# Four attention-and-feed-forward layers on one core: gathers one to a slot, two gather buffers, two copies on another engine, and one step moved

## The chip, the cores and the metric

The kernel runs on 1 core of one Trainium2 chip. The time is in device microseconds (us) of that core, taken as the median of repeated executions. One execution was also recorded by the hardware profiler; all rows below are from it. The engines are called as the profile calls them: PE (TensorE, the matrix engine; PEld is its weight load), DVE (VectorE), ACT (ScalarE), POOL (GpSimd) and SP (SyncE, which issues most DMAs). PS is PSUM, where PE writes.

## The reference, cut to what matters

Four layers of cross-attention plus feed-forward, with a residual sum after each. `x` is 8 batches of 256 rows of 256; the context is 77 rows a batch; 16 heads of 16.

```python
x = x + xattn0(layernorm(x), ctx, ctx, mask, bias)   # stage a0
x = x + timemix(layernorm(x))                        # f0
x = x + gelu_mlp(layernorm(x), ctx, ctx)             # m1
x = x + moe_top2(layernorm(x), 8 experts)            # r1 (routing), e1 (experts)
x = x + xattn2(layernorm(x), ctx, ctx, causal mask)  # a2: no query, key or value weights
x = x + shared(layernorm(x)) + moe_top1(...)         # r2, s2 (shared expert), e2 (experts)
x = x + xattn3(layernorm(x), ctx, ctx)               # a3: scores that are exactly 0 are masked
x = x + int8_linear(layernorm(x))                    # q3
```

A mixture-of-experts layer sends each row of `x` to one or two of 8 experts. Its outputs are therefore scattered over a buffer in device memory (`ys1` for e1, `ys2` for e2), and the stage that follows has to fetch the rows back by index before it adds them to `x`.

## The kernel before

Everything lives on chip; the stages run one after the other, and each ends with a wait of all engines for each other (`end_stage`). Each engine has a program of its own, executed strictly in order, and the programs meet by semaphores.

The three attention stages (a0, a2, a3) are one function, `attention(stage)`, written once for each engine. The work is cut into 32 units: a batch has UNITS = 4 of them (2 groups of 8 heads by 2 tiles of 128 rows). A loop over slots `s` runs on every engine, and in slot `s` each engine does its own steps of several units: scores of unit s, the transposes of unit s-2, the values of unit s-3. For one unit the steps are:

1. PE multiplies queries by keys into PS (`scores`, L1349). DVE adds the bias into `SC` (L951; in a3 ACT first makes a scaled copy, L725, and DVE does L947), and takes the maximum of each head (L955). POOL subtracts it (L538, the *shift*). ACT takes the exponential (L736).
2. DVE sums and inverts (L963, L965, `rs`). POOL makes two small copies: `LB` (128x104, L523: the columns of a pair of heads that don't fit in 128) and `rsx` (128x128, L525: the inverse sums spread over 16 columns each).
3. PE transposes the exponentials, `LB` and `rsx` into PS (L1358 to L1360, it waits for `rsx_ready`). ACT moves the result to `PT` (L750). PE multiplies by the values (L1370, L1372), and DVE scales (L974).

Once per batch come the out-projection on PE (L1293), the residual sum on DVE (L873), the row statistics (L880, L885), the reciprocal deviations on POOL (`deviations`, L473 to L484), the normalised rows on ACT (L695), their transposes on PE (L1271) and ACT's copy to `XT` (L702).

a2 and a3 have one more thing per batch, the rows of the experts: POOL issues indirect DMAs (`gather`, L501; each of them brings 128 rows of 256 f32, a2 needs 4 for a batch because each row has two experts, a3 needs 2), DVE adds them into `X` (`add_gathered`, L929 in a2, L932 in a3), and the sum is normalised and transposed as above. Functions give the slot in which each step of batch b stands: the gather 4b-8, the add 4b-6, the deviations 4b-5, the transposes 4b-4. So the loop begins at slot -8. There is one buffer for the gathered rows (`YG[stage]`, in `WE`), and the gather of batch b waits for `gathered_used`, that is for the add of batch b-1.

Before a3 the keys and values of the last layer are computed (`keys` L1278, `two_values` L1285), and the values are spread into block form by `value_blocks` (PE L1314, DVE L912 and L914). DVE then casts the int8 weights (L1230).

## Time and profile before

| | |
|---|---|
| time, median of 3 runs | 1257.38 us (1251.98 to 1260.51) |
| the profiled execution | 1259.21 us, of which the span from first to last instruction is 1257.5 us |
| busy: PE, DVE, ACT, POOL | 950.5 us (76%), 580.4 (46%), 399.7 (32%), 417.5 (33%) |
| mean granted PE clock | 0.826 of full speed |
| a2, from its first gather to its last copy to `XT` | 533.0 to 732.9 us |
| a3, from the first PE matmul of the keys | from 995.3 us |

How to read it: the shares of busy time are means over stages that differ, so they don't say what a stage waits for. For that a stage is cut out by its times, and one looks at which engine stood idle there and which instruction ended the wait. The PE clock has two levels, full (2.4 GHz, 1.00) and half (1.2 GHz, 0.50); a value between is a mix of both over the stretch.

### The profile page before, as it was taken

What the parts mean: (1) busy time and instruction counts of PE and PEld (TensorE: products, weight loads), DVE (VectorE), ACT (ScalarE), POOL (GpSimd) and SP (SyncE); (2) the same over time, 40 slices, a digit from 0 to 9 for tenths busy, and PEclk for the clock granted to TensorE, in tenths of its full rate; (3) what the DMA queues carried; (4) which work ended last, traced back from release to release, by engine and by line L of the source; (5) the groups of instructions that cost most, each with busy time, mean ns of one, the idle gap of its engine ahead of it and who ended that gap; (6) DMA issues with size and microseconds to landing.
All of it is one profiled execution on the core that took longest, in us unless ns stands there. A gap on an engine that the chain in (4) does not pass through costs nothing. (4 is left out here: it accounts for less than half of the span.)

```text
span 1257.5 us, 17575 instructions
## 1 busy us (share of the span) xinstructions
PE 950.5 (76%) x4999; PEld 638.8 (51%) x5000; DVE 580.4 (46%) x1233; ACT 399.7 (32%) x740; POOL 417.5 (33%) x802
## 2 busy tenths in 40 slices
PE   7688849674279999817677759997999967777832
PEld 5466537541157777614455515664666644555520
DVE  4688726554132222246677632221121146666727
ACT  4355423221013332213344512221222224455510
POOL 5556635330740000056656502110000035544413
PEclk9799869976569999955767968998999977776865
DMA  5870010000221212138100020002111100000001
GB/s 160 284 252 1 1 43 4 2 7 1 92 72 59 66 60 65 61 102 319 34 17 18 1 101 26 25 17 63 51 42 47 44 17 12 15 9 10 1 0 67
DMA packets 60176, 71.16 MB, mean 57 GB/s; under 512 B 8171, under 2 KB 51923, under 8 KB 60115
## 3 DMA queue, kind: packets, MB, share of 16 engines
q1 hardware_dynamic: 55507, 57.81, 13.9%
q0 software_dynamic: 4608, 12.59, 3.0%
q8 instruction: 32, 0.52, 0.2%
q14 instruction: 29, 0.24, 0.1%
HBM read 45.73 MB, written 24.64 MB: 56 GB/s over the span
## 5 line engine op out<-in xcount | busy, mean ns | idle before, releaser
L1527 PE MATMUL PS<-WE,tmp 128*128 x496 | 184.5, 515 | 0.0
L1178 DVE TENSOR_TENSOR tmp<-PS,tmp 128x352 f32<-128x352 f32 (+1 forms) x78 | 47.4, 608 | 259.7 <-ACT tmp L837 259.7
L501 POOL DMA_INDIRECT WE<-ys,slot_u x48 | 47.2, 982 | 345.7 <-DMA ys<-tmp 333.8
L538 POOL TENSOR_TENSOR tmp<-tmp,small 128x616 f32<-128x616 f32 x96 | 116.7, 1216 | 113.5 <-DVE small L955 113.1
L750 ACT ACTIVATE tmp<-PS 128x768 f32<-128x768 f32 x96 | 77.9, 811 | 172.2 <-PE PS L1360 171.5
L1527 PEld LDWEIGHTS PS<-WE,tmp 128*128 128x128 f32 x496 | 91.0, 193 | 59.6 <-issue 35.3
L1358 PE MATMUL PS<-ident,tmp 128*128 128x128 f32 x384 | 73.8, 325 | 56.7 <-POOL rsx L525 56.3
L837 ACT ACTIVATE tmp<-PS 128x352 f32<-128x352 f32 (+1 forms) x78 | 41.4, 531 | 218.0 <-PE PS L1527 218.0
L1547 PE MATMUL PS<-WE,tmp 128*128 (+1 forms) x418 | 101.0, 380 | 2.1 <-DVE tmp L1190 2.1
L1271 PE MATMUL PS<-ident,XN 128*128 128x128 f32 x240 | 49.6, 343 | 68.1 <-ACT XN L695 54.1
L1358 PEld LDWEIGHTS PS<-ident,tmp 128*128 128x128 f32 x384 | 53.2, 166 | 76.1 <-POOL rsx L525 69.6
L1293 PE MATMUL PS<-W,tmp 128*128 128x256 f32 x320 | 87.0, 424 | 3.6 <-ACT XT L702 2.3
L630 POOL DMA_INDIRECT xs<-tmp,slot_u x48 | 46.6, 971 | 122.8 <-DVE tmp L1165 113.0
L1370 PE MATMUL PS<-tmp,VL 128*128 128x128 f32 x192 | 55.6, 378 | 38.3 <-ACT tmp L750 31.3
L955 DVE TENSOR_REDUCE small<-tmp 128x8 f32<-128x616 f32 x96 | 76.3, 795 | 10.0 <-issue 1.4
L1547 PEld LDWEIGHTS PS<-WE,tmp 128*128 128x128 f32 (+1 forms) x418 | 74.7, 190 | 10.9 <-issue 3.4
L963 DVE TENSOR_REDUCE small<-tmp 128x8 f32<-128x616 f32 x96 | 75.0, 781 | 6.3 <-issue 2.7
L1271 PEld LDWEIGHTS PS<-ident,XN 128*128 128x128 f32 x240 | 33.2, 173 | 86.9 <-issue 77.4
L1293 PEld LDWEIGHTS PS<-W,tmp 128*128 128x128 f32 x320 | 65.4, 212 | 19.5 <-issue 10.2
L736 ACT ACTIVATE tmp<-tmp 128x616 f32<-128x616 f32 x96 | 68.3, 712 | 20.7 <-POOL tmp L538 20.3
L695 ACT ACTIVATE XN<-X,SHIFTS,RSTDS 128x256 f32<-128x256 f32 x88 | 47.7, 592 | 72.9 <-POOL SHIFTS L484 72.9
L951 DVE TENSOR_TENSOR tmp<-PS,tmp 128x616 f32<-128x616 f32 x64 | 50.2, 785 | 40.2 <-PE PS L1349 40.2
(200 smaller groups left out, 1618.8 us busy)
## 6 DMA issues: line engine op xcount, KB each, us to landing
tmp<-xs SPq DMA_DIRECT2D x62, 128.0 KB, 2.0
ys<-tmp SPq DMA_DIRECT2D x62, 128.0 KB, 1.7
xs<-WE SPq DMA_DIRECT2D x4, 1536.0 KB, 9.5
WE<-in_L_w SPq DMA_DIRECT2D x16, 352.0 KB
WE<-in_L_rgT SPq DMA_DIRECT2D x8, 512.0 KB
WE<-in_L_ruT SPq DMA_DIRECT2D x8, 512.0 KB
WE<-in_L_rdT SPq DMA_DIRECT2D x8, 512.0 KB
X<-in_x SPq DMA_DIRECT2D x8, 256.0 KB, 6.9
```

The source lines that it names most:

```text
L538: pool.tensor_tensor(sc, sc, spread(mx[:, q], SK), ALU.add).then_inc(shifted, 1)
L736: act.activation(SC[:, k % 4], SC[:, k % 4], ACT.Exp, scale=FAR if stage == "a3" else 1.0).then_inc(exp_done, 1)
L750: act.activation(PT[:, u % 4], PT_PSUM, ACT.Copy).then_inc(pt_ready, 1)
L951: dve.tensor_tensor(sc.rearrange("p (c h k) -> p c h k", c=CHUNKS, k=SK), S_PSUM.rearrange("p c (h k) -> p c h k", k=SK), bias, ALU.add).t ...
L955: dve.tensor_reduce(mx[:, k % 2], sc.rearrange("p (h k) -> p h k", h=HG), AX.X, ALU.max, negate=True).then_inc(max_ready, 1)
L963: dve.tensor_reduce(sm[:, q], SC[:, k % 4].rearrange("p (h k) -> p h k", k=SK), AX.X, ALU.add)
L1271: last = pe.transpose(PS[:, BANK_X, g * S + t * P:g * S + (t + 1) * P], src[:, t, g * P:(g + 1) * P], ident[:, :])
L1293: last = pe.matmul(PS[:, bank, t * D:(t + 1) * D], left[:, c, t * P:(t + 1) * P], right[:, c], start=c == 0, stop=c == G - 1)
L1358: pe.transpose(PT_PSUM[:, c * P:(c + 1) * P], p[:, c * PAIR:c * PAIR + P], ident[:, :])
L1370: pe.matmul(PS[:, BANK_OT, cols], VL[:, b * G + g], p[:, CHUNKS * P:(CHUNKS + 1) * P], start=True, stop=False)
L1527: last = pe.matmul(PS[:, 2 * q + k, 0:F], XS[:, q, c], w, start=c == 0, stop=c == G - 1)
L1547: last = pe.matmul(PS[:, 6, 0:D], HT[0:n, q, c], w, start=c == 0, stop=c == chunks - 1)
```

## The change

- Gathers: `gather_slot` now takes the tile t and the choice k, and each indirect DMA has a slot of its own: 4b-11 to 4b-8 in a2, 4b-11 and 4b-9 in a3. It stands at the end of POOL's slot, behind the shift, where before all of them stood at the start of slot 4b-8. The loop begins at slot -11.
- Two gather buffers, used by even and odd batches (in a2 the second lies in the space of `QT`, which a2 doesn't use; in a3 in `WE`). A gather now waits for the add of batch b-2. The DMAs of the two buffers count on two semaphores.
- In a2, ACT makes the copies to `LB` and `rsx`, after the exponential of its slot. In a0 and a3 POOL still does.
- In a3, `value_blocks` stands in slot 0 on PE and DVE, where before it stood ahead of the loop. So the rows of the first batch (and, on DVE, of the second) come ahead of it.

```diff
-        YG = dict(a2=WE[:, (E - 1) * EW:(E - 1) * EW + 2 * T * D].rearrange("p (t k d) -> p t k d", k=2, d=D),
-                  a3=WE[:, EW:EW + T * D].rearrange("p (t k d) -> p t k d", k=1, d=D))
+        YG = dict(a2=(WE[:, (E - 1) * EW:(E - 1) * EW + 2 * T * D], QTf[:, 0:2 * T * D]),
+                  a3=(WE[:, EW:EW + T * D], WE[:, EW + T * D:EW + 2 * T * D]))
...
-        def gather_slot(b):
+        def gather_slot(b, t, k, K):
-            return UNITS * b - 8
+            return UNITS * b - 11 + t * 2 + k * (2 // K)
...
-            def gather(stage, b):
+            def gathers(stage, s):
                 fed = FED_FROM[stage]
-                after(pool, gathered_used, FED[stage] + b if b else 0)
-                for t in range(T):
-                    for k in range(TOPK[fed]):
...
+                            if gather_slot(b, t, k, K) == s:
+                                after(pool, gathered_used, FED[stage] + b - 1 if b >= 2 else 0)
+                                pool.indirect_dma_start(
+                                    YG[stage][b % 2][:, t, k], None, a[BUFS[fed][1]][:, :],
...
             def attention(stage):                                   # POOL
-                    bg = batch_at(gather_slot, s)
-                    if bg is not None and stage in FED_FROM:
-                        gather(stage, bg)
...
-                    if 2 <= s < NU + 2:
+                    if 2 <= s < NU + 2 and stage != "a2":
...
+                    if stage in FED_FROM:
+                        gathers(stage, s)
...
                         act.activation(SC[:, k % 4], SC[:, k % 4], ACT.Exp, scale=FAR if stage == "a3" else 1.0).then_inc(exp_done, 1)
+                    if 2 <= s < NU + 2 and stage == "a2":           # ACT
...
+                        after(act, pt_psum, u - 1 if k >= 2 else 0)
+                        act.wait_ge(exp_done, u + 1)
...
+                        act.activation(LB[:, q].rearrange("p (c i) -> p c i", i=LEFT), left, ACT.Copy)
+                        act.wait_ge(rsum_ready, u + 1)
+                        act.activation(rsx[:, q].rearrange("p (h d) -> p h d", d=DH), spread(rs[:, q], DH), ACT.Copy).then_inc(rsx_ready, 1)
...
                 for s in slots_of(stage):                           # DVE
+                    if s == 0 and stage == "a3":
+                        for i in range(B // 2):
+                            value_blocks(2, i)
...
                 for s in slots_of(stage):                           # PE
+                    if s == 0 and stage == "a3":
+                        for i in range(B // 2):
+                            pe.wait_ge(v_ready, B // 2 + i + 1)
+                            value_blocks(2, i)
                     if s == 0 and stage != "a2":
                         queries(0)
+                    if s == 0 and stage == "a3":
+                        pe.wait_ge(blocks_ready, 12)
```

The first place is POOL's order in the middle of a2, around the gathers of one batch. L538 is the shift, L523 and L525 are the two copies, L501 a gather.

```order
L538 TENSOR_TENSOR tmp<-tmp,small 128x616 [waits max_ready]
L501 DMA WE<-ys,slot_u 128x256 [waits gathered_used]
L501 DMA WE<-ys,slot_u 128x256 x3
L523 COPY LB<-tmp 128x104 [waits pt_psum,exp_done]
L525 COPY rsx<-small 128x128 [waits rsum_ready]
L538 TENSOR_TENSOR tmp<-tmp,small 128x616 [waits max_ready]
```

After the change, the same stretch (L540 is the shift, L505 a gather, `tmp` and `WE` are the two buffers, L474 to L485 the deviations, L531 the added out-projection bias):

```order
L540 TENSOR_TENSOR tmp<-tmp,small 128x616 [waits max_ready]
L505 DMA tmp<-ys,slot_u 128x256 [waits gathered_used]
L540 TENSOR_TENSOR tmp<-tmp,small 128x616 [waits max_ready]
L505 DMA WE<-ys,slot_u 128x256 [waits gathered_used]
L540 TENSOR_TENSOR tmp<-tmp,small 128x616 [waits max_ready]
L505 DMA WE<-ys,slot_u 128x256 [waits gathered_used]
L474 COPY MEANS<-mv 128x2 [waits stats_ready,rstd_ready,shift_ready]
L475 TENSOR_TENSOR negmean<-mv,minus 128x2
L476 TENSOR_TENSOR veps<-mv,epsv 128x2
L478 TENSOR_TENSOR RSTDS<-veps,halfpow 128x2 [waits veps_ready]
L485 TENSOR_TENSOR SHIFTS<-negmean,RSTDS 128x2 [waits rstd_ready]
L531 TENSOR_TENSOR X<-X,rows 128x512 [waits xn_ready]
```

Four gathers in a row, ahead of the copies that PE waits for, have become one behind each shift, and the copies are gone from POOL.

The second place is ACT's order in a2: L736 is the exponential, L750 the copy to `PT`, L702 the copy to `XT`, L695 the normalised rows.

```order
L736 ACTIVATE tmp<-tmp 128x616 [waits shifted]
L702 ACTIVATE XT<-PS 128x2x256 [waits xt_psum]
L750 ACTIVATE tmp<-PS 128x768 [waits ot_ready,pt_psum]
L736 ACTIVATE tmp<-tmp 128x616 [waits shifted]
L750 ACTIVATE tmp<-PS 128x768 [waits ot_ready,pt_psum]
```

After (L740, L706, L763 are the same three):

```order
L740 ACTIVATE tmp<-tmp 128x616 [waits shifted]
L747 ACTIVATE LB<-tmp 128x104 [waits exp_done,pt_psum]
L749 ACTIVATE rsx<-small 128x128 [waits rsum_ready]
L706 ACTIVATE XT<-PS 128x2x256 [waits xt_psum]
L763 ACTIVATE tmp<-PS 128x768 [waits ot_ready,pt_psum]
L740 ACTIVATE tmp<-tmp 128x616 [waits shifted]
```

Each of ACT's slots has two more instructions between the exponential and the copies that wait for PE.

The third place is PE at the start of a3: L1314 are the value blocks, L1271 the transposes of the first batch's rows, L1301 the first queries, L1349 the first scores.

```order
L1314 MATMUL PS<-WE,firstrows 128x256 [waits blocks_ready,v_ready]
L1314 MATMUL PS<-WE,firstrows 128x256
L1314 MATMUL PS<-WE,leftrows 128x256 x2
L1271 MATMUL PS<-ident,XN 128x128 [waits xn_ready,kt_ready,blocks_ready]
L1271 MATMUL PS<-ident,XN 128x128 x3
L1301 MATMUL PS<-XT,W 128x256 [waits xt_ready]
L1301 MATMUL PS<-XT,W 128x256 x3
L1349 MATMUL PS<-KBD,tmp 128x154 [waits q_ready]
```

After (L1285 are the transposes, L1328 the value blocks, L1315 the queries, L1363 the scores):

```order
L1285 MATMUL PS<-ident,XN 128x128 [waits xn_ready,kt_ready]
L1285 MATMUL PS<-ident,XN 128x128 x3
L1328 MATMUL PS<-WE,firstrows 128x256 [waits v_ready]
...
L1328 MATMUL PS<-WE,leftrows 128x256 x2
L1315 MATMUL PS<-XT,W 128x256 [waits xt_ready]
L1315 MATMUL PS<-XT,W 128x256 x3
L1363 MATMUL PS<-KBD,tmp 128x154 [waits q_ready,blocks_ready]
```

The transposes of the first rows have moved ahead of the value blocks, which now stand between them and the queries. On DVE the blocks have moved behind the adds and statistics of the first two batches in the same way.

## Rows read from the trace of the kernel before

**Rows 1.** Windows of a2: busy us per engine (instructions), PE clock, DMA share, GB/s.
```profile
601.73:623.80 22.07, 14.92 (x112) 9.91 (x112) 15.53 (x31) 8.82 (x14) 14.49 (x28) 0.73 0.08 25
667.94:685.93 17.99, 17.00 (x104) 11.88 (x108) 11.98 (x23) 7.23 (x12) 10.61 (x24) 0.57 0.03 9
685.93:700.21 14.28, 11.29 (x116) 8.02 (x117) 12.01 (x24) 9.10 (x14) 9.31 (x18) 1.00 0.01 1
```
**Rows 2.** Waits in a2, 601.73 to 689.97: total us, times, longest.
```profile
PE PS L1358 <- POOL rsx L525: 19.6, 7, 4.4
```
**Rows 3.** Timeline of POOL in a2: start, us, instruction, idle before and what ended it.
```profile
574.64 1.04 POOL L501 DMA_INDIRECT WE<-ys,slot_u  x1 [0.16 <-issue]
...
623.80 0.29 POOL L525 COPY rsx<-small 128x128 f32<-128x128 f32 x1
...
662.92 1.04 POOL L501 DMA_INDIRECT WE<-ys,slot_u  x1
...
667.94 0.29 POOL L525 COPY rsx<-small 128x128 f32<-128x128 f32 x1
...
685.93 0.30 POOL L525 COPY rsx<-small 128x128 f32<-128x128 f32 x1 [0.90 <-DVE small L965]
```
**Rows 4.** Groups by line, POOL and ACT, 601.73 to 623.80: busy us, mean ns, idle before.
```profile
L501 POOL DMA_INDIRECT WE<-ys,slot_u x4 | 3.9, 972 | 1.1 <-issue 1.1
...
L695 ACT ACTIVATE XN<-X,SHIFTS,RSTDS 128x256 f32<-128x256 f32 x4 | 2.2, 589 | 0.0
```
**Rows 5.** Groups by line and shape, ACT, whole span: the nearest to the new copies.
```profile
L812 ACT ACTIVATE PR<-LG 128x128 f32<-128x128 f32 x1 | 0.3, 309 | 3.9 <-DVEq L1109 3.9
```
**Rows 6.** Timeline of one slot late in a2, after the last gather.
```profile
692.96 0.72 ACT L736 ACTIVATE tmp<-tmp 128x616 f32<-128x616 f32 x1
...
693.63 0.60 PE L1358 MATMUL PS<-ident,tmp 128*128 128x128 f32 x4
```
**Rows 7.** Timeline of the start of a2.
```profile
551.46 1.83 DVE L929 SCALAR_TENSOR_TENSOR X<-WE,gate,X 128x256 f32<-128x256 f32 x4 [8.58 <-DMA WE<-ys,slot_u]
...
561.18 2.39 POOL L538 TENSOR_TENSOR tmp<-tmp,small 128x616 f32<-128x616 f32 x2
...
566.52 2.21 DVE L929 SCALAR_TENSOR_TENSOR X<-WE,gate,X 128x256 f32<-128x256 f32 x4 [0.72 <-DMA WE<-ys,slot_u]
```
**Rows 8.** DMA issues of 544 to 552 and of 574 to 592: median us to landing.
```profile
WE<-ys,slot_u POOLq DMA_INDIRECT x4, 2.7
...
WE<-ys,slot_u POOLq DMA_INDIRECT x4, 5.7
```
**Rows 9.** All adds of a2: ns min/median/max, first and last start.
```profile
L929 DVE SCALAR_TENSOR_TENSOR X<-WE,gate,X x32: 471/481/1156, 539.9 to 678.6; 128x256 f32<-128x256 f32 x32
```
**Rows 10.** Timeline of the start of a3.
```profile
1006.67 0.69 DVE L905 COPY WE<-PS 77x512 f32<-77x512 f32 x1 [1.04 <-PE PS L1285]
...
1014.78 0.42 DVE L1230 CAST WE<-WE 128x512 bf16<-128x512 int8 x1
...
1020.53 1.09 PE L1271 MATMUL PS<-ident,XN 128*128 128x128 f32 x4 [6.99 <-ACT XN L695]
...
1022.40 3.75 PE L1301 MATMUL PS<-XT,W 128*128 128x256 f32 x8 [0.78 <-ACT XT L702]
1023.47 0.76 DVE L932 TENSOR_TENSOR X<-X,WE 128x256 f32<-128x256 f32 x2 [6.00 <-DMA WE<-ys,slot_u]
...
1029.05 0.90 PE L1349 MATMUL PS<-KBD,tmp 32*128 32x154 f32 x8 [2.90 <-ACT tmp L715]
```
**Rows 11.** Chain that ended last, start of a3: start, us, piece.
```profile
1006.63 6.92 PE PS L1314 x32
```
**Rows 12.** The same chain at the start of e2, PE's first matmuls after idling.
```profile
858.50 4.67 PE PS L1527 x8
...
863.38 3.44 PE PS L1527 x8
```
**Rows 13.** Timeline of a3: PE behind the gathers of one batch.
```profile
1069.75 1.11 PE L1358 MATMUL PS<-ident,tmp 128*128 128x128 f32 x4 [0.29 <-POOL rsx L525]
```

More of the change, by code:

```diff
@@ L160, in build @@
         XR, YO, XD = (f.rearrange("p (u d) -> p u d", d=D) for f in (XRf, YOf, XDf))
-        YG = dict(a2=WE[:, (E - 1) * EW:(E - 1) * EW + 2 * T * D].rearrange("p (t k d) -> p t k d", k=2, d=D),
-                  a3=WE[:, EW:EW + T * D].rearrange("p (t k d) -> p t k d", k=1, d=D))
+        YG = dict(a2=(WE[:, (E - 1) * EW:(E - 1) * EW + 2 * T * D], QTf[:, 0:2 * T * D]),
+                  a3=(WE[:, EW:EW + T * D], WE[:, EW + T * D:EW + 2 * T * D]))
+        YG = {stage: [f.rearrange("p (t k d) -> p t k d", t=T, d=D) for f in pair] for stage, pair in YG.items()}
         shared_w = [W[:, 2 * k:2 * k + 2].rearrange("p a g d -> p (a g d)") for k in range(2)]
@@ L219, in build @@
         xt2_psum = sem("xt2_psum")
-        gathered = sem("gathered"); gathered_used = sem("gathered_used")
+        gathered = [sem(f"gathered{i}") for i in range(2)]; gathered_used = sem("gathered_used")
         tri_ready = sem("tri_ready")
@@ L281, in slots_of @@
         def slots_of(stage):
-            return range(gather_slot(0) if stage in FED_FROM else 0, transpose_slot(B - 1) + 1)
+            return range(gather_slot(0, 0, 0, 1) if stage in FED_FROM else 0, transpose_slot(B - 1) + 1)
         def norm_order(stage):
@@ L303, in build @@
         FED = dict(a2=0, a3=B)
-        GATHERED = dict(a2=0, a3=16 * TOPK["e1"] * NT)
+        GATHERED = dict(a2=0, a3=16 * TOPK["e1"] * NT // 2)
         def end_stage(engine, name):
@@ L493, in context_keys @@
                 last.then_inc(kbd_ready, 1)
-            def gather(stage, b):
+            def gathers(stage, s):
                 fed = FED_FROM[stage]
-                after(pool, gathered_used, FED[stage] + b if b else 0)
-                for t in range(T):
-                    for k in range(TOPK[fed]):
-                        pool.indirect_dma_start(YG[stage][:, t, k], None, a[BUFS[fed][1]][:, :],
-                                                bass.IndirectOffsetOnAxis(ap=slot_u[:, k, b * T + t:b * T + t + 1], axis=0)
-                                                ).then_inc(gathered, 16)
+                K = TOPK[fed]
+                for b in range(B):
+                    for t in range(T):
+                        for k in range(K):
+                            if gather_slot(b, t, k, K) == s:
+                                after(pool, gathered_used, FED[stage] + b - 1 if b >= 2 else 0)
+                                pool.indirect_dma_start(
+                                    YG[stage][b % 2][:, t, k], None, a[BUFS[fed][1]][:, :],
+                                    bass.IndirectOffsetOnAxis(ap=slot_u[:, k, b * T + t:b * T + t + 1], axis=0)
+                                ).then_inc(gathered[b % 2], 16)
             def attention(stage):
@@ L736, in attention @@
                         act.activation(SC[:, k % 4], SC[:, k % 4], ACT.Exp, scale=FAR if stage == "a3" else 1.0).then_inc(exp_done, 1)
+                    if 2 <= s < NU + 2 and stage == "a2":
+                        k = s - 2
+                        u, q = u0 + k, k % 2
+                        after(act, pt_psum, u - 1 if k >= 2 else 0)
+                        act.wait_ge(exp_done, u + 1)
+                        left = SC[:, k % 4].rearrange("p (c n) -> p c n", n=PAIR)[:, :, P:PAIR]
+                        act.activation(LB[:, q].rearrange("p (c i) -> p c i", i=LEFT), left, ACT.Copy)
+                        act.wait_ge(rsum_ready, u + 1)
+                        act.activation(rsx[:, q].rearrange("p (h d) -> p h d", d=DH), spread(rs[:, q], DH), ACT.Copy).then_inc(rsx_ready, 1)
                     bq = batch_at(queries_slot, s)
@@ L920, in add_gathered @@
                 K = TOPK[FED_FROM[stage]]
-                dve.wait_ge(gathered, GATHERED[stage] + 16 * K * T * (b + 1))
+                dve.wait_ge(gathered[b % 2], GATHERED[stage] + 16 * K * T * (b // 2 + 1))
                 dve.drain()
@@ L926, in add_gathered @@
                     for t in range(T):
-                        x, y = X[:, b * T + t], YG[stage][:, t, k]
+                        x, y = X[:, b * T + t], YG[stage][b % 2][:, t, k]
                         if stage == "a2":
@@ L1226, in _ @@
                 values_evacuate(4, i, False)
-            for i in range(B // 2):
-                value_blocks(2, i)
             dve.wait_ge(last_loaded, 16 * 3)
@@ L1575, in _ @@
             pe.wait_ge(kt_ready, 2 * G)
-            for i in range(B // 2):
-                pe.wait_ge(v_ready, B // 2 + i + 1)
-                value_blocks(2, i)
-            pe.wait_ge(blocks_ready, 12)
             attention("a3")
```

## The prediction

> **What bounds the kernel now.** The shares of the whole span name no engine, so I cut out the stages that the change touches, and read a2 first in windows of one batch, from one `rsx` copy to the one four units later. A batch with a gather in it takes 22.07 us, and no engine is full in that time: DVE is busy 15.53, PE 14.92, POOL 14.49, at a granted clock of 0.73. A batch after the last gather (it has also no add and no second normalisation) takes 14.28 at a clock of 1.00 [rows 1]. So a batch with gathers must lose time to a wait. The view of the waits names it: PE stands still before its transposes until POOL has written `rsx`, up to 4.4 us at once, seven times in four batches, 19.6 us in all [rows 2]. The timeline of POOL shows what POOL did then: the four gathers stand in a row ahead of the copies, at 0.97 us each and 0.28 between them, so 5.0 us [rows 4]. The `rsx` copy at 667.94 comes just behind such a burst that began at 662.92. Behind the long idle time PE also runs at half clock: of the 17.99 us that follow the last burst, PE is busy 17.00 at a clock of 0.57 [rows 1, 3].
>
> How often: there are five bursts between the first scores and the last, the first at 574.64 and the last at 662.92; from 623.80 to 667.94 two periods take 44.14, that is 22.07 each [rows 3].
>
> **The change part by part.** The sum is made against the profiled execution: a span of 1257.5 us, 1259.21 with what lies around it, which is 1.83 above the median of 1257.38.
>
> *The burst in a2.* Spread over four slots, each gather stands behind a shift, and the next work of POOL is a shift again, after a maximum that DVE delivers no sooner than one slot later. POOL has room for this: 14.49 of busy time per batch, less the copies (4 pairs; `rsx` takes 0.29 [rows 3], `LB` counted the same, so 0.58 a pair), is some 12.2 in a period of 17 or more. What is late next is DVE. Its work of a batch is 15.53 [rows 1]; the batch at full clock shows 14.28 - 12.01 = 2.27 of gaps and waits beside its work, so a batch with gathers should take 15.53 + 2.27 = 17.8 us; I take 17.7, since some of the gaps are covered by the longer add. From below it is bounded by DVE's work with half of these gaps, 16.6. From above it is bounded by the last period in the row, 17.99, plus what it left out: in that window DVE did 23 of its 31 instructions, because it had worked ahead during the burst, and PE at 0.57 was the bound. I put that end at 19.5. At 17.7 each of five periods loses 22.07 - 17.7 = 4.4, together 21.9; the period from 667.94 to 685.93 goes from 17.99 to 17.7, another 0.3. Sum -22.2, between -12 and -28.
>
> The gather also comes later within its batch: its last DMA is issued at the end of slot 4b-8, the add stands at the end of slot 4b-6. Between them lie two slots of DVE, over 6 us (two of three times 3 us at least); a landing takes 2.7 us, and 5.7 while the expert weights are loaded, at 574 to 592 [rows 8]. So the add doesn't wait, except for about 0.5 us in the one or two batches under the load; I leave that in the range. The semaphores for the second buffer wait for the add of batch b-2, which is long past, so nothing queues up on POOL behind them.
>
> *The start of a2.* Before, the gathers of batch 1 waited for the add of batch 0 and stood behind its deviations, and the add of batch 1 at 551.46 had waited 8.58 us for them. With two buffers two of the four go out behind those of batch 0, and only two follow the deviations: the add comes two gathers of 0.97 + 0.28 sooner, 2.5. The next burst of four stood ahead of the first shift at 561.18; after the change one gather does, so 3.7 less for the first shift on top of the 2.5, but the second shift needs the second scores and gains only some 3.5. The add of batch 2 at 566.52 has its last gather issued about 4 us sooner, under the load [rows 7, 8]. I take -3.6; from -1.5 (only the first wait) to -5.5.
>
> *The copies on ACT.* The nearest ACT row, 128x128, takes 0.309 us [rows 5]; two of them at most 0.62, against POOL's 0.58, so the work itself costs nothing. What changes is the order: on POOL they ran beside ACT's exponential, now they queue behind it. Queued behind them on ACT are the copies to `XT` and `PT`; who waits is PE with its transposes. In a slot without gathers the exponential ran from 692.96 to 693.68, PE began to transpose at 693.63 [rows 6]; with the copies on ACT that would be 693.68 + 0.62 = 694.3, 0.67 later. In slots where PE has an out-projection or DVE's sums come late the delay is covered. I count 0.5 per batch for the 9 slots without gathers at the end (2.25 batches), +1.1; between 0 and 2.5 (every slot but the covered ones). In the batches with gathers DVE's add makes slots longer than ACT's chain, and I count nothing beyond the bounds above.
>
> *The value blocks of a3.* On DVE they lay between the last values (end 1007.36) and the cast at 1014.78: with them gone the cast, the add and the normalisation of batch 0 come 7.4 us sooner. Batch 1 gains more, since one of its two gathers no longer waits for anything and the other only for the deviations of batch 0: its add stood at 1023.47 after a wait of 6.00. But PE still has to do the blocks, now between the transposes of batch 0 (1020.53 less 7.4, so 1013.1 to 1014.2) and the queries. They took 6.92 [rows 10, 11], right behind other matmuls; now PE idles 6.5 us before, and it comes back at half clock, as it does in the row at 1020.53, where four transposes take 1.09. The nearest row for the price of that is the start of e2, where the first eight matmuls took 4.67 and the next 3.44, 1.23 more [rows 12]; the transposes take part of it, the blocks are longer, I take +2.0. So the blocks end at 1014.2 + 8.9 = 1023.1, the queries take about 2.0 at full clock (3.75 at half [rows 10]), ACT's copy 0.6 with its hops, and the first scores come at about 1026 where they came at 1029.05: -3.0. If PE is at full clock from the start, -5; if it stays at half through the blocks and queries, 13.8 + 3.75 make 1032.5, +3.5.
>
> *The gathers of a3* are off the path: PE waits 0.29 us behind a burst [rows 13], and I count 0.
>
> Sum: -22.2 - 3.6 + 1.1 - 3.0 = -27.7 us. The span would be 1229.8; on the median, 1257.38 - 27.7 = 1229.7, and I say 1230.
>
> **A rule against it.** An add in a2 has four instructions; the median is 0.481 us, the longest 1.156, each of them beside a shift on POOL, so a collision costs 0.68 [rows 9]. The Trainium skill, "SBUF — State Buffer", section "Who interferes with whom", says that a DVE instruction with two SBUF inputs contends with a GpSimd instruction that reads SBUF, and that the later one is blocked until the first has ended. The shift agrees with it; no row here shows a gather beside an add.
>
> **The rivals.**
> *Adds that meet gathers.* Now a gather (0.97) stands behind the shift in the very slot of the add. If one holds the other up as the shift does, DVE loses 0.7 to 1.0 more in each of six batches, 5 us in all: 1235. For it speaks the longest add; against it, that it may be POOL, which has room, that waits.
> *PE stays at the lower clock.* If DVE's long add in each batch leaves PE idle enough, the clock stays near 0.57 and the period near 19.5, as at 667.94: five times 2.6 is 12.9, the last period costs 1.5, the end of a2 2.5, the starts bring 4.5, together -13: 1244. Against it speaks the clock of 1.00 after 686 [rows 1], with PE busy 11.29 of 14.28.
> *Slower: ACT in series at half clock.* If a unit's steps can't overlap, two slots take a shift 1.2 [rows 7], an exponential 0.72 [rows 6], the copies 0.6, six transposes 1.6 (four took 1.09 at half clock) and scores 0.9 [rows 10], and, as an estimate, two passes of DVE 1.6 (each as one of the shift's two, less a third) and hops of 0.5: 7.1. A batch has twice that, an out-projection like the queries' 3.75, two times four row transposes 2.2 [rows 10], and its normalisations on ACT 2.2 [rows 4]: 22.3, and some 20 without the rows of the experts. Then the five periods gain nothing, the period at 667.94 loses 4.1, the nine slots at the end lose (20 - 14.28) x 2.25 = 12.9, and the starts bring 6.6: +10, so 1268. It decides from a period of about 20.8, where gain and loss are equal. It needs PE at half clock through all of a2, which no window shows.
>
> **How the numbers follow.** The forecast has 0.66, the adds 0.08, the lower clock 0.19, the series 0.05, 0.02 for the rest. The range of 8 in 10 goes from 1217 (a period of 16.6, both starts at their best) to 1246 (the lower clock). Within 1% of 1257.38, 12.6 us, is about what a measurement of this kernel can't tell from no change. Faster by over 1% (below 1244.8): the forecast, the adds and half of the lower clock, 0.83. Same: 0.12. Slower: 0.05.
>
> **What would show it.** In a2 the period from one `rsx` to the fourth after it should be near 17.7 wherever a batch has gathers; the waits of PE for `rsx` should be below 2 us each and end on ACT; the clock of these windows should be above 0.8. The last batches should take 14.3 to 15.4. In a3 the first scores should come some 31 us after the first matmul of the keys, where now 33.7 lie between 995.3 and 1029.05. The prediction is wrong if DVE isn't the engine that is late next, above all if the period follows the PE clock.

## The result, and the profile after

The changed kernel takes 1219.01 us (median of 4 runs, 1215.30 to 1219.45) against 1254.68 for the kernel before (4 runs; the 1257.38 of the forecast is the median of the first three): a ratio of 0.9705, 95% interval 0.9658 to 0.9753. That is 35.7 us less, more than the 27.7 forecast; the time is in the stated range, 2 us above its lower end and 11 below the forecast of 1230. The two profiled executions lie 40.7 apart (spans of 1257.5 and 1216.8).

Where the 40.7 lie, by the same marks in both timelines (the first gather of a2, the first router instruction behind a2, the first matmul of the keys, the first scores of a3):

| stretch | before | after | difference | forecast |
|---|---|---|---|---|
| up to the first gather of a2 | 533.0 | 528.5 | -4.5 | 0 |
| a2, first gather to end | 199.9 | 176.3 | -23.6 | -24.7 |
| router, shared expert, e2 | 262.4 | 262.3 | -0.1 | 0 |
| first matmul of the keys to first scores | 33.7 | 35.6 | +1.9 | -3.0 |
| first scores of a3 to the end | 228.4 | 214.1 | -14.3 | 0 |

The first line holds no edit: the kernels below, with the same code there, have their first gather between 529.3 and 534.2. It is what differs between executions, and most of why the traces differ by more than the medians.

The windows of a2, one batch each, from one `rsx` copy (now on ACT) to the fourth behind it, in the columns of [rows 1]:

```profile
591.49:608.99 17.50, 14.60 (x111) 9.61 (x111) 15.73 (x33) 10.44 (x24) 13.16 (x20) 0.78 0.10 31
608.99:625.36 16.37, 13.15 (x116) 9.16 (x114) 15.05 (x32) 10.66 (x24) 12.58 (x19) 0.92 0.11 33
625.36:642.41 17.05, 12.92 (x111) 8.47 (x111) 15.73 (x33) 10.54 (x23) 12.11 (x19) 0.90 0.11 32
642.41:658.87 16.46, 14.07 (x114) 9.73 (x113) 15.14 (x32) 10.57 (x24) 8.84 (x15) 0.81 0.01 1
658.87:677.19 18.32, 15.87 (x110) 10.99 (x109) 12.39 (x25) 8.96 (x20) 7.48 (x10) 0.69 0.00 1
```

In the first four lines, up to the last add, periods of 22.07 have become 16.4 to 17.5, and DVE is now busy 15.0 to 15.7 of each. The last line is the exception, with PE at a clock of 0.69. The two periods ahead of these took 17.47 and 17.49, at a clock of 0.50 and 0.80 and with DMA traffic of 392 and 257 GB/s; in the first of them DVE was busy 13.57 only. The wait of PE for `rsx` in the first four windows (total us, times, longest), where [rows 2] had 19.6 in seven:

```profile
PE PS L1372 <- ACT rsx L749: 6.8, 11, 0.9
```

What sets the period can be read from DVE's own waits, in the same view. Before, from 601.73 to 689.97, DVE waited above all for PE's scores:

```profile
DVE tmp L951 <- PE PS L1349: 19.9, 8, 4.1
```

In the first four windows after the change these are all the waits of DVE that the view has ("issue" means that it waited for nothing the profile shows):

```profile
DVE small L976 <- issue: 0.7, 4, 0.2
DVE small L978 <- issue: 0.4, 1, 0.4
```

So DVE waits for no other engine there; the rest of a period is gaps between its instructions that are too short for this view.

POOL's timeline in the same stage shows one gather behind each shift, and a wait for DVE's maximum behind the gather, so POOL has room:

```profile
632.73 1.21 POOL L540 TENSOR_TENSOR tmp<-tmp,small 128x616 f32<-128x616 f32 x1
634.10 1.04 POOL L505 DMA_INDIRECT tmp<-ys,slot_u  x1 [0.16 <-issue]
635.87 1.21 POOL L540 TENSOR_TENSOR tmp<-tmp,small 128x616 f32<-128x616 f32 x1 [0.73 <-DVE small L968]
637.23 0.97 POOL L505 DMA_INDIRECT tmp<-ys,slot_u  x1 [0.16 <-issue]
```

At the start of a3 the timeline reads so (it answers to [rows 10, 11]):

```profile
979.83 0.76 DVE L945 TENSOR_TENSOR X<-X,WE 128x256 f32<-128x256 f32 x2 [0.15 <-issue]
...
984.82 1.08 PE L1285 MATMUL PS<-ident,XN 128*128 128x128 f32 x4 [6.40 <-ACT XN L699]
...
985.70 1.91 PE L1328 MATMUL PS<-WE,firstrows 77*128 77x256 f32 x4
...
999.35 2.59 PE L1315 MATMUL PS<-XT,W 128*128 128x256 f32 x8
...
1002.72 0.54 PE L1363 MATMUL PS<-KBD,tmp 32*128 32x154 f32 x8 [0.78 <-ACT tmp L719]
```

and the chain that ended last has the value blocks as one piece:

```profile
985.90 13.65 PE PS L1328 x32
```

DVE's first add comes early, as forecast: the transposes of the first rows begin 17.7 us after the first matmul of the keys, where they began 25.2 after it. But PE waits 6.40 for the normalised rows and then makes all the blocks at half clock, in 13.65 where they took 6.92.

The rest of a3 is the surprise. One batch in the middle of it, of the kernel before:

```profile
1097.80:1121.63 23.83, 19.26 (x121) 13.33 (x121) 15.31 (x30) 11.70 (x19) 11.53 (x25) 0.71 0.04 12
```

and the same units after the change:

```profile
1071.10:1090.20 19.10, 15.74 (x98) 10.91 (x98) 14.97 (x30) 8.93 (x15) 11.64 (x25) 0.73 0.05 15
```

Two periods later neither kernel has a gather in the window (the last number, GB/s, is 1 to 2). Before and after:

```profile
1145.10:1167.75 22.65, 18.91 (x122) 13.32 (x121) 15.31 (x30) 11.70 (x19) 9.48 (x24) 0.73 0.00 1
1110.60:1129.29 18.69, 14.21 (x119) 10.33 (x112) 15.31 (x30) 11.12 (x19) 9.46 (x23) 0.91 0.01 2
```

The seven periods of a3 were 18.4, 21.1, 21.7, 23.8, 23.5, 22.7, 18.2 before and are 17.9, 21.0, 21.4, 19.1, 20.4, 18.7, 15.9 now. Something in a3 that I had counted at 0 was worth 14 us between these two traces.

### The profile page after: what moved, and what is told of

It reads as the page before. It is cut to its first block and busy times, and to the rows that moved or that the text cites. A ratio compares the mean times of both kernels' runs of the same rounds, so it can differ in the third digit from the quotient of the medians.

```text
span 1216.8 us, 17575 instructions
## 1 busy us (share of the span) xinstructions
PE 934.3 (77%) x4999; PEld 630.0 (52%) x5000; DVE 580.0 (48%) x1233; ACT 412.7 (34%) x804; POOL 404.3 (33%) x738
## 3 DMA queue, kind: packets, MB, share of 16 engines
q1 hardware_dynamic: 55507, 57.81, 14.3%
## 5 line engine op out<-in xcount | busy, mean ns | idle before, releaser
L540 POOL TENSOR_TENSOR tmp<-tmp,small 128x616 f32<-128x616 f32 x96 | 116.7, 1215 | 114.8 <-DVE small L968 114.0
L505 POOL DMA_INDIRECT WE<-ys,slot_u x32 | 32.4, 1011 | 341.7 <-DMA ys<-tmp 335.8
L763 ACT ACTIVATE tmp<-PS 128x768 f32<-128x768 f32 x96 | 77.9, 811 | 117.9 <-PE PS L1374 117.2
L1285 PE MATMUL PS<-ident,XN 128*128 128x128 f32 x240 | 48.2, 335 | 66.1 <-ACT XN L699 52.0
L1372 PE MATMUL PS<-ident,tmp 128*128 128x128 f32 x384 | 70.0, 312 | 35.4 <-POOL rsx L527 21.9
L1372 PEld LDWEIGHTS PS<-ident,tmp 128*128 128x128 f32 x384 | 50.3, 159 | 53.4 <-POOL rsx L527 29.9
L1285 PEld LDWEIGHTS PS<-ident,XN 128*128 128x128 f32 x240 | 32.3, 169 | 84.8 <-issue 75.2
L740 ACT ACTIVATE tmp<-tmp 128x616 f32<-128x616 f32 x96 | 68.4, 712 | 19.2 <-POOL tmp L540 18.4
L1307 PEld LDWEIGHTS PS<-W,tmp 128*128 128x128 f32 x320 | 64.5, 209 | 18.7 <-issue 9.6
L1384 PEld LDWEIGHTS PS<-tmp,VL 128*128 128x128 f32 x192 | 33.3, 218 | 65.5 <-ACT tmp L763 63.9
```

The costliest lines, as they stand in the source:

```text
L540: pool.tensor_tensor(sc, sc, spread(mx[:, q], SK), ALU.add).then_inc(shifted, 1)
L740: act.activation(SC[:, k % 4], SC[:, k % 4], ACT.Exp, scale=FAR if stage == "a3" else 1.0).then_inc(exp_done, 1)
L763: act.activation(PT[:, u % 4], PT_PSUM, ACT.Copy).then_inc(pt_ready, 1)
L1285: last = pe.transpose(PS[:, BANK_X, g * S + t * P:g * S + (t + 1) * P], src[:, t, g * P:(g + 1) * P], ident[:, :])
L1307: last = pe.matmul(PS[:, bank, t * D:(t + 1) * D], left[:, c, t * P:(t + 1) * P], right[:, c], start=c == 0, stop=c == G - 1)
L1372: pe.transpose(PT_PSUM[:, c * P:(c + 1) * P], p[:, c * PAIR:c * PAIR + P], ident[:, :])
```

## The experiments

All kernels are edits of the changed kernel (1219.01), unless the text says "alone". Segments of a2 and a3 are cut as in the table above.

| kernel | median us | ratio to before, 95% | a2 | keys to first scores | first scores to end |
|---|---|---|---|---|---|
| `u_blocks` | 1214.39 | 0.9683 (0.9645 to 0.9720) | 171.3 | 32.3 | 218.0 |
| `u_a3burst` | 1228.66 | 0.9792 (0.9752 to 0.9831) | 171.0 | 35.8 | 228.4 |
| `u_copies` | 1221.04 | 0.9745 (0.9686 to 0.9805) | 175.6 | 35.7 | 213.2 |
| `u_a2burst` | 1235.76 | 0.9861 (0.9822 to 0.9900) | 188.2 | 35.8 | 217.3 |
| `o_spread2` | 1228.92 | 0.9780 (0.9706 to 0.9854) | 174.3 | 33.8 | 227.1 |
| `o_copies` | 1243.57 | 0.9913 (0.9881 to 0.9945) | 188.3 | 33.6 | 226.3 |
| `v_first` | 1213.20 | 0.9659 (0.9607 to 0.9712) | 172.2 | 29.1 | 216.6 |
| `f_a3burst` | 1228.49 | 0.9795 (0.9748 to 0.9842) | 170.9 | 35.9 | 225.6 |
| `g_pair` | 1218.37 | 0.9697 (0.9656 to 0.9738) | 175.6 | 37.0 | 219.7 |
| `s_single` | 1239.91 | 0.9865 (0.9820 to 0.9910) | 181.4 | 35.8 | 227.4 |
| `best` | 1208.70 | 0.9632 (0.9592 to 0.9672) | 171.1 | 29.2 | 215.8 |
| `best2` | 1205.97 | 0.9618 (0.9586 to 0.9649) | 173.1 | 28.8 | 210.4 |

The last column also holds the last stage, q3; from the end of the seven periods to the end of the span the profiles differ by up to 5 us (70.7 to 75.8). Where it matters, the sum of the seven periods of a3 is given below instead.

**a2: bursts back, copies still on ACT (`u_a2burst`).**

```diff
-        def gather_slot(b, t, k, K):
+        def gather_slot(b, t, k, K, spread=True):
+            if not spread:
+                return UNITS * b - 8
```

For a2 `spread` is false here; its gathers stand at the start of POOL's slot again, with one buffer.

> The changed kernel with the gathers of a2 as before: four in a row in slot 4b-8 at the start of POOL's slot, one buffer; copies stay on ACT, a3 stays changed. Theory A (the spread is what brings the gain of a2): periods back to 22, total 1240 to 1244. Rival (ACT's copies alone take the transposes out of the burst's way, and only the shift waits behind it): periods 18 to 19, total 1223 to 1228.

1235.76, between the two ranges. The periods are 20.1, 20.8, 19.1, 19.0, 19.0: worse than 17, but not 22. So the copies on ACT take part of the burst's cost away.

**a2: copies back on POOL (`u_copies`).**

```diff
-                    if 2 <= s < NU + 2 and stage != "a2":           # POOL
+                    if 2 <= s < NU + 2:
-                    if 2 <= s < NU + 2 and stage == "a2":           # ACT
```

> The changed kernel with the copies LB and rsx of a2 back on POOL; gathers and value blocks stay changed. Theory A (the spread gathers alone bring the gain of a2, the copies on ACT cost up to 5 us at the end of a2): batches with gathers stay at 16.4 to 17.5, the last batches go from 18.3 to 14.3, total 1215 to 1218. Rival (a gather at the end of POOL's slot stands ahead of the next slot's copies, 0.97 plus 0.28 each time, four times a batch): periods near 20, total 1230 to 1235.

1221.04, and the runs go from 1214.0 to 1227.1, so a difference of 2 us from the changed kernel isn't shown. By the trace the rival is out: periods with gathers are 16.2 to 17.9, but for one of 19.5. The last whole period is 14.27.

**Each of the two alone in the kernel before (`o_spread2`, `o_copies`).** The first has the gathers of a2 spread, with two buffers, and nothing else; the second only the copies of a2 on ACT.

> The kernel before (1254) with one part of the change alone: the gathers of a2 one to a slot with two buffers; copies on POOL, gathers of a3 in a burst, value blocks ahead of the loop. Theory A (this alone takes the burst's wait out of a2): a2 from its first gather takes 171 to 177 us instead of 200, total 1226 to 1231. Rival (needs the copies on ACT too): a2 185 or more, total 1239 or more.

> The kernel before (1254) with one part of the change alone: the copies of a2 on ACT; both bursts, one buffer, value blocks ahead of the loop. Theory D (the two parts overlap: either takes PE's transposes out from behind the burst, and what is left of the burst is the shift behind it): periods 19 to 21, a2 near 188 us, total 1241 to 1244. Rival (as the prediction counted them: the copies on ACT bring nothing and cost 1): 1253 to 1256.

Alone, the spread gathers bring 24.3 us (1253.22 to 1228.92) and the copies 9.7 (to 1243.57); by a2 itself 25.6 and 11.6 of 199.9. With both, a2 takes 170.9 to 176.3 in the seven profiles that have this code of a2, so the spread alone is as good as both within what executions differ by. On top of the spread the copies on ACT bring nothing that these runs show (`u_copies`). The two parts take away the same wait. The timeline of `o_copies` shows what is left of the burst when the copies don't stand behind it:

```profile
612.50 1.04 POOL L509 DMA_INDIRECT WE<-ys,slot_u  x1 [0.16 <-issue]
...
616.36 0.95 POOL L509 DMA_INDIRECT WE<-ys,slot_u  x1 [0.30 <-issue]
617.33 1.22 POOL L546 TENSOR_TENSOR tmp<-tmp,small 128x616 f32<-128x616 f32 x1
...
618.58 0.72 ACT L746 ACTIVATE tmp<-tmp 128x616 f32<-128x616 f32 x1 [3.33 <-POOL tmp L546]
...
619.73 0.66 PE L1377 MATMUL PS<-ident,tmp 128*128 128x128 f32 x4 [3.58 <-ACT rsx L755]
```

The shift stands behind the burst, the exponential behind the shift, and the copies, now on ACT, behind the exponential: PE waits for ACT instead of POOL.

**The second buffer (`s_single`).** The two buffers of each stage are made one, gathers still one to a slot, and a gather waits again for the add of the batch before:

```diff
-                                after(pool, gathered_used, FED[stage] + b - 1 if b >= 2 else 0)
+                                after(pool, gathered_used, FED[stage] + b if b else 0)
```

> The changed kernel (1219.0) with one gather buffer a stage instead of two; gathers still one to a slot. The first gather of a batch then stands at the end of POOL's slot 4b-11 and waits for the add of the batch before it, which DVE makes in slot 4b-10, so POOL and the next shift wait too. Theory (the second buffer is needed for the spread): the shift comes 2 to 3.5 us later once in each batch, seven batches in a2 and fewer us in a3, total 1232 to 1245. Rival (the slack of POOL covers it): 1218 to 1223.

1239.91: most of the gain is gone. POOL's timeline in a3, with DVE's add of the batch before as what ended the wait:

```profile
1062.33 1.22 POOL L540 TENSOR_TENSOR tmp<-tmp,small 128x616 f32<-128x616 f32 x1
1067.62 1.04 POOL L505 DMA_INDIRECT WE<-ys,slot_u  x1 [4.07 <-DVE X L945]
```

and in the waits of 1040 to 1130:

```profile
PE PS L1372 <- POOL rsx L527: 19.0, 4, 5.1
```

In a3 the gather waits 2.9 to 4.5 us in each batch from the third on, and the copies behind it hold PE. All queries but the first take 2.0 us here, at full clock, and the second to fourth periods are still 23.6, 24.1 and 23.6: here the wait sets the period, not the clock at the queries.

**a3: its burst back (`u_a3burst`).** The edit of `u_a2burst`, for a3 in place of a2.

> The changed kernel with the gathers of a3 as before: two in a row in slot 4b-8, ahead of the copies, and one buffer; a2 and the value blocks stay changed. Theory A (the spread gathers of a3 bring its 14 us): a3 from its first scores is 10 to 14 us longer, 1229 to 1233. Theory B (clock state by the blocks or by chance): at most 2 us longer, 1219 to 1221.

1228.66 against 1219.01, 9.6 more (the intervals of the ratios just touch), and a3 from its first scores is back at 228.4 with the periods of the kernel before to 0.5 us (17.9, 21.3, 21.7, 24.0, 23.5, 22.6, 18.2), though the blocks stay moved. It isn't chance either: the seven periods add up to 147.5 to 149.3 in the four profiles with the bursts of a3 as before (the kernel before, `u_a3burst`, `o_spread2`, `o_copies`) and to 134.4 to 136.5 in the five with these gathers spread and nothing else done to a3's batches (the changed kernel, `u_blocks`, `u_copies`, `u_a2burst`, `v_first`). So the spread gathers bring what a3 gains, and theory B is out. The edit takes the second buffer back together with the place; no gather waits for the single buffer here (POOL is idle 0.16 before each burst). PE in one of its batches:

```profile
1082.09 1.03 PE L1378 MATMUL PS<-ident,tmp 128*128 128x128 f32 x4 [2.06 <-POOL rsx L533]
...
1087.38 1.12 PE L1378 MATMUL PS<-ident,tmp 128*128 128x128 f32 x4 [0.50 <-POOL rsx L533]
...
1091.13 3.78 PE L1321 MATMUL PS<-XT,W 128*128 128x256 f32 x8
```

The wait behind the burst is again a small one (0.50; 0.29 in [rows 13]), but all of PE's work there runs at half clock: four transposes in 1.12, the queries in 3.78. They take 3.6 to 3.8 in the last four batches here, and in the kernel before.

**The burst with PE kept busy (`f_a3burst`).** `u_a3burst` with

```diff
                         out_projection(bo)
+                        if stage in ('a3',):
+                            for _ in range(16):
+                                pe.transpose(PS[:, 5, 2 * P:3 * P], ident[:, :], ident[:, :])
```

> The changed kernel with the gathers of a3 in a burst as before (1228.7) and 16 transposes more on PE behind each out-projection of a3, whose result nobody reads: they fill the 2 us in which PE waits there for rsx. Theory C (the burst costs time because PE falls to half clock behind that wait, and the queries then take 3.8 instead of 2.0): queries at 2.0 in nearly all batches, periods of 19 to 20 instead of 21.3 to 24.0, total 1215 to 1220. Rival (the burst costs its own time on POOL, whatever the clock): periods stay above 21, total 1226 to 1231.

1228.49, no change. But the condition of theory C didn't come about: from the third batch on the queries took 3.66, 3.27, 3.78, 2.97 and 3.78, and only the last ones 2.0. So the run doesn't refute theory C. The timeline says why the queries stayed slow:

```profile
1098.70 1.91 PE L1430 MATMUL PS<-ident 128*128 128x128 f32 x16
...
1100.92 0.66 PE L1378 MATMUL PS<-ident,tmp 128*128 128x128 f32 x4 [0.31 <-POOL rsx L533]
...
1104.67 0.95 POOL L509 DMA_INDIRECT WE<-ys,slot_u  x1 [0.31 <-issue]
...
1106.19 0.66 PE L1378 MATMUL PS<-ident,tmp 128*128 128x128 f32 x4 [1.80 <-POOL rsx L533]
```

The transposes behind the fill run at full clock (0.66 for four). But then PE reaches the copies behind the burst sooner and waits 1.80 us for them where the slow PE had waited 0.50, and soon after this wait it is at half clock again, as the clock of these two windows shows, the third number from the end:

```profile
1098.70:1106.88 8.18, 5.41 (x51) 4.13 (x49) 6.97 (x14) 3.45 (x6) 6.28 (x13) 1.00 0.11 31
1106.88:1113.71 6.83, 6.76 (x32) 4.77 (x31) 3.93 (x9) 2.66 (x4) 3.96 (x11) 0.50 0.01 4
```

Behind three bursts of this profile the wait is 1.80 to 1.81 and the clock falls 0.7 to 1.7 us after it. So the small wait in the other kernels doesn't mean that the burst costs nothing: PE's half clock hid the wait. Of the later periods only the last, which has no gather, follows queries at 2.0: it takes 16.9 as in `best` and `best2`, where `u_a3burst` takes 18.2.

**The pair in another place (`g_pair`).**

```diff
-            return UNITS * b - 11 + t * 2 + k * (2 // K)
+            return UNITS * b - 11 + t * 2 + k if K == 2 else UNITS * b - 10
```

> The changed kernel with the two gathers of a batch of a3 together again, 2.3 us in a row, but at the end of POOL's slot 4b-10, ahead of the deviations, where POOL waits 1.9 us for DVE's statistics anyway (before the change they stood two slots later, ahead of the copies that PE waits for). Theory E (what a gather costs is what stands behind it on POOL in that slot): as the change or better, 1214 to 1220, periods of a3 as with the spread gathers. Rival (two in a row cost in any place): 1226 to 1231, periods above 21.

1218.37: by the median theory E holds, two in a row cost no more than two apart where nothing that PE waits for is next. Its runs spread widely (1213.9 to 1227.7), and the profiled one is the slowest of them: there the seven periods add up to 139.0, two of them are above 21 (21.9 and 22.5), and PE waits 2.61 us for `rsx` in a batch where it waits 2.08 after the change. So a cost of some us isn't excluded. POOL there:

```profile
1059.20 1.03 POOL L505 DMA_INDIRECT WE<-ys,slot_u  x1 [0.16 <-issue]
1060.53 0.95 POOL L505 DMA_INDIRECT WE<-ys,slot_u  x1 [0.30 <-issue]
1061.49 0.19 POOL L474 COPY MEANS<-mv 128x2 f32<-128x2 f32 x1
```

Behind the pair stand the deviations, for which POOL waits 1.94 us in the changed kernel; here they start without a wait.

**The value blocks back (`u_blocks`), and a third order (`v_first`).** The first undoes the move. In the second PE makes the blocks at their old place, and only DVE puts the first batch's add and statistics ahead:

```diff
-                    if s == 0 and stage == "a3":                     # DVE
+                    if s == add_slot(0) + 1 and stage == "a3":
                         for i in range(B // 2):
                             value_blocks(2, i)
...
+            for i in range(B // 2):                                  # PE, ahead of the loop
+                pe.wait_ge(v_ready, B // 2 + i + 1)
+                value_blocks(2, i)
             attention("a3")
```

> The changed kernel (1219.0 us) with the value blocks of a3 back ahead of the loop; gathers and copies stay changed. Theory A (each part acts by itself): the blocks run at full clock again, 6.9 us instead of 13.7, and the first rows come later again, so the first scores come 33.7 us after the first matmul of the keys instead of 35.4, and the rest of a3 stays as it is after the change (188.8 from the first copy rsx to the end... no more than 2 us off): 1217. Theory B (the 14 us that a3 gains after its first scores come from a state of the PE clock that the moved blocks set off): a3 after its first scores goes back to its old length, the total to 1229 to 1231.

> The changed kernel with another order at the start of a3: PE makes the value blocks at once behind the values, as before the change, and DVE adds the first batch's rows and makes their statistics ahead of the copies of the blocks. If the half clock behind PE's idle 6.5 us was what made the moved blocks dear, and DVE's chain of the first rows what PE waits for in the old order, then the blocks take about 8.5 us with a wait of 1.5 in the midst, the queries 2.0, and the first scores come 22 to 25 us after the first matmul of the keys, where the changed kernel has 35.6 and the one with the blocks back 32.3: 1205 to 1209. Rival (what is won at the start is given back by a lower clock in the batches behind): 1213 to 1218.

With the blocks back the first scores come 32.3 us after the keys, 3.3 sooner than with the move, and the median is 1214.39, though the intervals of the ratios overlap, so the time alone doesn't show that the move costs. The seven periods add up to 135.5, so theory B of `u_blocks` is out. In `u_blocks` each group of four matmuls of the blocks takes 1.03 us, where it takes 1.91 after the change. The third order has 29.1, less of a gain than I had expected:

```profile
979.44 1.03 PE L1328 MATMUL PS<-WE,leftrows 77*128 77x256 f32 x4
...
981.66 1.16 PE L1328 MATMUL PS<-WE,firstrows 77*128 77x256 f32 x4 [1.20 <-DVE VL L927]
...
982.62 1.91 PE L1328 MATMUL PS<-WE,leftrows 77*128 77x256 f32 x4
...
989.58 3.56 PE L1315 MATMUL PS<-XT,W 128*128 128x256 f32 x8 [0.78 <-ACT XT L706]
```

A wait of 1.20 us in the midst of the blocks, and PE is at half clock 1 us later, through the rest of the blocks and nearly all of the queries. Against full clock this costs some 4.5 us (three groups at 1.91 instead of 1.03, four transposes at 1.06 instead of 0.66, the queries at 3.56 instead of 2.00), of the 4 to 7 by which 29.1 misses the expectation.

**The best of it (`best`, `best2`).** `v_first` with the fill of `f_a3burst` behind the out-projections of a3, and then with 8 such transposes in a2 as well.

> The kernel with the first rows ahead of the copies of the blocks on DVE (1213.2), with 16 transposes more behind each out-projection of a3 that nobody reads, to keep PE busy through its wait of 2 us. Theory C' (with spread gathers the clock at the queries is what is left: a batch of a3 takes 19 where they take 2.0 and 21 where they take 3.8): queries at 2.0 in all batches behind the second, periods of 18.5 to 19.5, total 1205 to 1210. Rival (the clock falls elsewhere, or something else sets the period): no change beyond 3 us, 1210 to 1216.

> The fastest kernel so far (1208.7) with 8 transposes more behind each out-projection of a2 as well, that nobody reads, where PE waits about 1 us for rsx. If DVE sets the period of a2 in the changed kernel (15.0 to 15.7 us of work in periods of 16.4 to 17.5), a higher PE clock brings little there: periods stay at 16.3 to 17.5, total 1206 to 1211. Rival (the period of a2 follows the PE clock): periods of 15.5 to 16.0 throughout, total 1199 to 1204.

1208.70 and 1205.97. The interval of `best2` (0.9586 to 0.9649) lies below that of the changed kernel, so it is faster than that one; between `best` and `best2`, and between `best` and `v_first`, the intervals overlap. Of the eight queries five are at 2.0 in `best` and six in `best2` (four in the changed kernel), and the periods of a3 in `best` are 19.0, 18.5, 19.1, 20.2, 18.7 from the second on. The windows of a2 in `best2`:

```profile
607.00:624.00 17.00, 13.25 (x124) 9.14 (x125) 15.31 (x32) 10.88 (x24) 12.82 (x20) 1.00 0.11 32
641.00:658.00 17.00, 12.89 (x124) 8.84 (x120) 15.62 (x32) 10.88 (x24) 9.87 (x20) 1.00 0.03 9
```

The clock is 1.00 in these two stretches, and the periods stay at 16.4 to 18.0 (17.0 and 16.7 for the two that lie wholly at 1.00): with the 17.5 at a clock of 0.50 in the changed kernel, the period of a2 doesn't follow the PE clock.

## Why the prediction was right, and where not

*The burst in a2 and what is late next.* Right, and by its mechanism. The periods came to 16.4 to 17.5 where 17.7 was forecast, with waits for `rsx` of at most 0.9 us that end on ACT. That DVE is late next was the point on which the forecast rested: in the four windows up to the last add DVE waits for no other engine, and `best2` at full clock has the same periods, with DVE busy 15.3 to 15.6 of 17. No run made DVE's work smaller, so this is read from waits and not from an edit; and the first period, with DVE busy 13.57 of 17.47 at a PE clock of 0.50, isn't DVE's. From the first `rsx` to the one 28 units later the trace lost 143.0 - 120.7, that is 22.4 before rounding, with -22.2 + 1.1 forecast. What the forecast couldn't say is that the copies alone, without the spread, bring 9.7 (`o_copies`): it had them only as a cost. Its sum stands because the two parts overlap, and on top of the spread the copies bring nothing that can be seen.

*The copies on ACT.* The term of +1.1, 0.5 for a batch, was for the last batches. The last whole period is 14.26 and 14.27 with the copies on POOL and the gathers spread (`o_spread2`, `u_copies`) and 14.7 to 16.0 in the ten other profiles of experiments, which have them on ACT: 0.5 to 1.7 for that batch, so a cost of the right sign and somewhat larger. The 18.32 of the changed kernel's own trace stands alone and goes with its clock of 0.69.

*The start of a2.* -3.6 forecast; from the first gather to the first `rsx` it went from 31.3 to 28.0, -3.3. The add of batch 1 waited 6.10 where it had waited 8.58 [rows 7], the 2.5 of the forecast.

*The value blocks of a3.* Wrong in sign by the trace: +1.9 in place of -3.0. The first rows did come 7.5 us sooner, as forecast. The step that failed is "the transposes take part of it, the blocks are longer, I take +2.0". The blocks took 6.73 more, because the half clock that PE came back with held through all of them; this was the upper bound of that paragraph (13.8 for the blocks), and I took the nearer row of e2 instead.

*The gathers of a3.* Wrong: "off the path: PE waits 0.29 us behind a burst [rows 13], and I count 0". They cost 9.6 us by the medians of `u_a3burst` and the changed kernel, 14 by the traces. The row was read rightly but was the smallest of such waits in the trace: behind the next three bursts PE waits 1.82, 0.43 and 0.83. And a small wait doesn't put the burst off the path. The chain that ended last in the kernel before runs through both gathers to PE's transposes and the queries (start, us, piece):

```profile
1112.36 1.03 POOL WE L501
1113.70 0.96 POOL WE L501
1114.94 0.24 POOL rsx L525
1115.23 1.12 PE PS L1358 x4
1119.06 3.71 PE PS L1301 x8
```

PE's wait was small because PE was itself late, at half clock: four transposes take 1.11 and 1.12 behind waits of 0.29 and 0.43, and 0.66 behind the wait of 1.82. `f_a3burst` put PE at full clock there and the wait became 1.80.

How the gain divides between this wait and the clock at the queries can be read in part. The fifth period takes 23.5 in the four kernels with the bursts as before, where the queries at its start take 3.78. With the gathers spread it takes 20.2 to 21.1 where these queries take 3.7 to 3.8 (five profiles), and 17.5 and 18.1 where they take 2.0 (`best2`, `u_blocks`). So with queries alike the burst costs 2.3 to 3.3 in that batch, and the slow queries, with what else runs at half clock, another 2 to 4. In the last two periods neither kernel has a gather, and still they went from 22.7 and 18.2 to 18.7 and 15.9, with queries that went from 3.78 and 3.62 to 2.0: 6.2 of the 14.9 that the seven periods lost lie there and go with the clock. Why the clock at the queries stays low in every late batch with the burst, and changes from batch to batch without it, is open; `f_a3burst` shows only that it falls behind the burst's wait.

*The rivals.* ACT in series didn't come, and a lower clock didn't make the period longer: the clock of the six periods up to the last add was 0.50, 0.80, 0.78, 0.92, 0.90 and 0.81, so not above 0.8 throughout as the prediction asks, and the period at 0.50 is 17.47 where that rival has 19.5. Adds that meet gathers cost nothing that can be seen: 14 adds that ran beside a gather alone took 0.47 to 0.49 us, as the others do. The longest grew, from 1.156 in [rows 9] to 1.485,

```profile
L942 DVE SCALAR_TENSOR_TENSOR X<-WE,gate,X x16: 471/481/1485, 535.6 to 628.2; 128x256 f32<-128x256 f32 x16
```

but that one began together with a shift (557.22 and 557.21), where the other five long ones began 0.33 to 0.34 behind theirs; each of the six ended 0.28 after the end of its shift. That agrees with the Trainium skill, "SBUF — State Buffer", section "Who interferes with whom", by which a DVE instruction with two SBUF inputs contends with a GpSimd instruction that reads SBUF.

*The sum.* The total was in the range by terms that hold (a2) and two misses of opposite sign in a3, +4.9 at its start and -14.3 behind it by the traces, of which the second is the larger. Their sum, -9.4, is of the size of the 8.0 by which the medians beat the forecast. That the misses partly cancel is luck: `u_blocks`, without the first of them, has 1214.39, below the range.

## What to carry to other kernels

Asynchronous work that an engine must issue costs what stands behind it on that engine; before asking how to make it shorter, look for a slot where the engine waits anyway (`g_pair`, as far as its median goes), and give it a buffer, so that its own wait doesn't take the place of the burst (`s_single`). A small wait proves that a cost is absent only if the engine that waits is on time: look at its clock in that very row, at the other rows of the same kind, and at the chain that ended last. An experiment that is to raise the clock tests its theory only where the clock did rise (`f_a3burst`). And price a step that is moved behind an idle PE at half clock too, for its whole length: here it ran so for all its 13.65 us.

## What was not expected of the hardware

A single wait of 1.20 us in the midst of back-to-back matmuls (`v_first`) was followed by half clock from 1 us later on, for the 6 us of blocks and transposes behind it. Of the waits of 2.08 to 2.09 in a3 of the changed kernel, those that ended at 1037.63 and 1078.20 were followed by half clock within 1.1 us, those at 1059.09 and 1099.86 by full clock (at 1059.09 four transposes in 0.66) for the rest of their batch. And after an idle time of 6.40 us, 13.65 us of back-to-back matmuls ran at half clock to their end; only the queries behind them were faster (2.59 for what takes 2.00 at full and 3.78 at half clock).
